# K normalised, then turned by VectorE in 32x32 blocks and ordered through DRAM, in a gated cross-attention block

### What does this kernel compute?

```python
x = x + tanh(g_xattn) * attention(layernorm(x), ctx_4096)
x = x + tanh(g_ffn)   * moe(layernorm(x))      # 3 experts, top 2 per batch

def attention(latents, context):               # both [32, 64, 512]
    kv = concatenate([context, latents], axis=1)
    q = (latents @ Wq)                         # 32 heads of 128
    k, v = (kv @ Wk), (kv @ Wv)                # 8 KV heads of 128, 4 query heads each
    q, k = rms_norm(q) * q_norm_w, rms_norm(k) * k_norm_w
    probs = softmax(q @ k.T / sqrt(128))
    return (probs @ v) reshaped @ Wo
```

### What was edited?

For all iterations but the first, TensorE no longer turns K. VectorE scales a K cell one unit later than before, in its PSUM bank, turns it there in 32x32 blocks into `k_blocks` (the former `khat`) in SBUF; SyncE stores that in a new DRAM scratch of four cells; ScalarE issues four reads that put the cell into `kT` one unit after that, and multiplies it there by the norm weights before its use. ScalarE's squares of K, which are written over `k_blocks`, now wait for the store. `kT` has another order of axes, so the score product reads K in four pieces of 32 columns. TensorE's projection of the next K or V waits for the block turn rather than for the copy of the turned bank. Rows of x2 are stored cell by cell within an iteration rather than four at once behind it. Left out below are the declarations of the scratch and the semaphores, and two thresholds that follow from the stores by cells.

```diff
         p_blocks = part(GRP)
-        kT = kT_all.rearrange("p (c b h k) -> p c b h k", c=CELLS, h=2, b=NB)
+        kT = kT_all.rearrange("p (c i b h k) -> p c i b h k", c=CELLS, i=4, h=2, b=NB)
+        k_blocks = khat_all
...
-        def k_turn(it, s):
-            if isinstance(it, int) and it == 0 and 1 <= s <= CELLS:
-                return s - 1, s - 1, k_bank(True, s - 1)
+        def first_turn(it, s):
+            return s - 1 if isinstance(it, int) and it == 0 and 1 <= s <= CELLS else None
+        def k_written(it, s):
             if s > CELLS and not is_last(it):
-                return it * CELLS + (s - 1), s - 5, k_bank(False, s - 5)
+                return it * CELLS + (s - CELLS), s - 5
             if s == 0 and not (isinstance(it, int) and it == 0):
-                return it * CELLS + 3, 3, k_bank(False, 3)
+                return it * CELLS, 3
...
-        def k_taken(it, s):
-            if isinstance(it, int) and it == 0 and 1 <= s <= CELLS:
-                return k_turn(it, s)
+        def k_read(it, s):
             if s > CELLS + 1 and not is_last(it):
-                return it * CELLS + (s - 2), s - 6, k_bank(False, s - 6)
+                return it * CELLS + (s - 5), s - 6
             if s < 2 and not (isinstance(it, int) and it == 0):
-                return it * CELLS + 2 + s, 2 + s, k_bank(False, 2 + s)
+                return it * CELLS + (s - 1), 2 + s
+            return None
+        def k_before(it, s):
+            if s > CELLS and not is_last(it):
+                return it * CELLS + (s - 1), k_bank(False, s - 5)
+            if s == 0 and not (isinstance(it, int) and it == 0):
+                return it * CELLS + 3, k_bank(False, 3)
+            return None
+        def k_weighted(it, s):
+            if s < CELLS and not (isinstance(it, int) and it == 0):
+                return it * CELLS + (s - 3), s
...
-                sp.wait_ge(x2_out, 16 * (q - 1))
+                sp.wait_ge(x2_out, 16 * CELLS * (q - 1))
...
-            def store_y(q):
-                sp.wait_ge(y_added, (q + 1) * (UNITS * ITS))
-                sp.dma_start(x2_rows[:, q * CELLS:(q + 1) * CELLS, 0:D], y[:, q % 2 * CELLS:(q % 2 + 1) * CELLS, :]).then_inc(x2_out, 16)
+            def store_y(q, c):
+                sp.wait_ge(y_added, (q + 1) * (UNITS * ITS) - CELLS + c + 1)
+                sp.dma_start(x2_rows[:, q * CELLS + c, 0:D], y[:, q % 2 * CELLS + c, :]).then_inc(x2_out, 16)
...
+            def put_k(turned, cell):
+                sp.wait_ge(k_blk, turned)
+                sp.dma_start(k_dram[cell], k_blocks).then_inc(k_out, 16)
...
+                written = k_written(it, s)
+                if written and not isinstance(written[0], int):
+                    written = sp.snap(written[0]), written[1]
...
                     put_p(turned, s % 2)
+                    if written:
+                        put_k(*written)
...
-            def iteration_loads(it, ctx=True, x=True, y_of=None):
+            def iteration_loads(it, ctx=True, x=True, y_of=None, y_to=None):
...
                         load_y(y_of, s)
+                    if y_to is not None and 2 <= s < 2 + CELLS:
+                        store_y(y_to, s - 2)
...
                 iteration_loads(it)
-            iteration_loads(ITS)
-            store_y(0)
+            iteration_loads(ITS, y_to=0)
...
                 iteration_loads(it)
-            iteration_loads(2 * ITS, y_of=2)
-            store_y(1)
+            iteration_loads(2 * ITS, y_of=2, y_to=1)
...
             iteration_loads(GATED - 1, x=False)
-            iteration_loads(GATED, ctx=False, x=False, y_of=3)
-            store_y(2)
+            iteration_loads(GATED, ctx=False, x=False, y_of=3, y_to=2)
...
                 act_e.wait_ge(k_done, n + 1)
+                if not isinstance(n, int) or n > CELLS:
+                    act_e.wait_ge(k_out, n * 16 - CELLS * 16)
...
                 last.then_inc(k_sq, 1)
+            def get_k(turned, cell):
+                act_e.wait_ge(k_out, turned * 16)
+                for j in range(4):
+                    src = k_dram[cell].rearrange("(i k) (j x) -> j k i x", i=4, j=4)
+                    act_e.dma_start(kT_all[j * 32:(j + 1) * 32, cell * 512:(cell + 1) * 512].rearrange("k (i x) -> k i x", i=4),
+                                    src[j]).then_inc(k_in, 16)
+            def weigh_k(turned, c):
+                act_e.wait_ge(k_in, turned * 64)
+                t = kT_all[:, c * 512:(c + 1) * 512]
+                nc.scalar.activation(t, t, ACT.Copy, scale=kw).then_inc(kT_set, 1)
...
                         softmax(i - 2)
+                    if k_read(it, s):
+                        get_k(*k_read(it, s))
...
                             gate_strength(it - ITS, cell_no, j, y[:, bass.ds(at, 1), :].rearrange("p a d -> p (a d)"))
+                    if k_weighted(it, s):
+                        weigh_k(*k_weighted(it, s))
...
-            def k_turned(n, c, bank):
-                dve.wait_ge(tk_done, n + 1)
-                V.tensor_scalar(kT[:, c, :, :, :].rearrange("p b h k -> p (b h k)"), bank, kw, None, ALU.mult).then_inc(kT_set, 1)
+            def first_turned(c):
+                dve.wait_ge(tk_done, c + 1)
+                V.tensor_scalar(kT_all[:, c * 512:(c + 1) * 512].rearrange("p (i x k) -> p x i k", i=4, x=2 * NB),
+                                k_bank(True, c).rearrange("p (x i k) -> p x i k", x=2 * NB, i=4), kw, None, ALU.mult).then_inc(kT_set, 1)
...
                 dve.wait_ge(k_pow, n + 1)
-                V.tensor_tensor(khat[:, :, :, :], by_pair(bank),
+                V.tensor_tensor(khat[:, :, :, :] if isinstance(n, int) and n < CELLS else by_pair(bank), by_pair(bank),
...
                                 ALU.mult).then_inc(k_set, 1)
+            def turn_kb(n, bank):
+                dve.wait_ge(k_set, n + 1)
+                turn_blocks(bank, k_blocks).then_inc(k_blk, 1)
...
                     i = it * UNITS + s
-                    new, taken = k_new(it, s), k_taken(it, s)
+                    new = k_new(it, s)
...
                         row_max(i - 2)
-                    if taken and not (start and s <= CELLS):
-                        k_turned(*taken)
...
                         ln_apply(p, xrow, xn)
+                    if k_before(it, s):
+                        scale_k(*k_before(it, s))
+                        turn_kb(*k_before(it, s))
...
                         turn_p(i - 2)
-                    if taken and start and s <= CELLS:
-                        k_turned(*taken)
+                    if first_turn(it, s) is not None:
+                        first_turned(first_turn(it, s))
...
                         k_sum(new[0])
-                    if new:
+                    if start and s < CELLS:
...
-            def turn_k(n, c, bank):
-                pe.wait_ge(k_set, n + 1)
+            def turn_k(c):
+                pe.wait_ge(k_set, c + 1)
+                bank = k_bank(True, c)
...
                 for r in range(GRP):
-                    last = mm(ps_s[:, r * HD:(r + 1) * HD], qT[:, r * P:(r + 1) * P], kT[:, c, r // 2, hh, :], start=True, stop=True)
+                    last = mm(ps_s[:, r * HD:(r + 1) * HD], qT[:, r * P:(r + 1) * P], kT[:, c, :, r // 2, hh, :], start=True, stop=True)
...
                         turn_h(0)
-                    if k_turn(it, s):
-                        turn_k(*k_turn(it, s))
+                    if first_turn(it, s) is not None:
+                        turn_k(first_turn(it, s))
...
                             pe.wait_ge(vlo_set, it * CELLS + CELLS)
+                        elif start and s == 5:
+                            pe.wait_ge(kT_set, CELLS)
                         else:
-                            pe.wait_ge(kT_set, it * CELLS + (s - 1))
+                            pe.wait_ge(k_blk, it * CELLS + (0 if s == 5 else s - 5))
...
                             pe.wait_ge(w_lo_set, it * TURNS + 4 - FIRST_LO)
-                            pe.wait_ge(kT_set, it * CELLS + 3)
+                            pe.wait_ge(k_blk, it * CELLS - 1)
```

More of the change, by code:

```diff
@@ L40, with flamingo_block @@
     ROWS += _n
-def flamingo_block(nc, x, ctx_cols, g_xattn, g_ffn, wq, wk, wv, wo, qnw, knw, gate_w, gate_b, w1, b1, w2, b2, consts, x2_dram, p_dram, q_dram, out):
+def flamingo_block(nc, x, ctx_cols, g_xattn, g_ffn, wq, wk, wv, wo, qnw, knw, gate_w, gate_b, w1, b1, w2, b2, consts, x2_dram, p_dram, q_dram, k_dram, out):
     fp32, f32r, i32 = mybir.dt.float32, mybir.dt.float32r, mybir.dt.int32
@@ L221, in flamingo_block @@
             "q_squared", "q_eps", "q_rsqrt", "qhat_set", "q_blocks_turned", "q_out", "qT_in"))
-        k_sq, k_eps, k_pow, k_set = (sem(n) for n in ("k_squared", "k_eps", "k_rsqrt", "khat_set"))
+        k_sq, k_eps, k_pow, k_set, k_blk, k_out, k_in = (sem(n) for n in ("k_squared", "k_eps", "k_rsqrt", "khat_set", "k_blocks_turned", "k_out", "kT_in"))
         vhi_set, vlo_set, kT_set = (sem(n) for n in ("v_hi_set", "v_lo_set", "kT_set"))
```

(5 more changed lines are left out.)

### What did one profiled run look like?

One profiled execution on the slowest core, in us unless ns is written; L12 is line 12 of the kernel. 1 busy time (PEld: TensorE's weight loads), 2 busy tenths in 40 slices (PEclk: granted clock), 3 DMA queues, 4 the chain that ended last, 5 costly groups with the idle time before them and its releaser, 6 DMA issues.

```text
span 1584.0 us, 32224 instructions
## 1 busy us (share of the span) xinstructions
PE 1554.0 (98%) x9356; PEld 1372.8 (87%) x9356; DVE 1182.4 (75%) x2359; ACT 900.3 (57%) x3415; POOL 660.3 (42%) x613
## 2 busy tenths in 40 slices
PE   6999999999999999999999999999999999899998
PEld 6888889889889888888988888988898887788886
DVE  5677776767778787777777777787887776787764
ACT  4555555555656555556555556656565656545443
POOL 4454444454545454444545454445454555200000
PEclk9999999999999999999999999999999999999999
DMA  5566555555565555566655555565556566411111
GB/s 188 153 199 191 160 180 169 179 172 174 171 196 173 173 174 172 170 182 194 198 179 161 184 154 179 174 192 188 171 169 187 164 204 210 140 45 44 43 48 28
DMA packets 260311, 254.56 MB, mean 161 GB/s; under 512 B 31088, under 2 KB 178800, under 8 KB 260208
## 3 DMA queue, kind: packets, MB, share of 16 engines
q1 hardware_dynamic: 240288, 218.32, 45.9%
q10 hardware_dynamic: 19920, 34.95, 6.0%
HBM read 177.08 MB, written 76.09 MB: 160 GB/s over the span
## 4 chain that ended last, share of the span: by engine, by line
PE 90%; DVE 5%; DMA 1%; POOL 1%; ACT 1%; issue 1%; SPq 0%; DVEq 0%; ACTq 0%
PE ps_kv L1562 8%; PE ps_kv L1564 8%; PE ps_kv L1563 8%; PE ps_q L1564 8%; PE ps_q L1562 8%; PE ps_q L1563 8%; PE ps_y L1564 7%; PE ps_y L1562 7%; PE ps_y L1563 7%; PE ps_s L1608 7%; PE ps_o L1562 3%; PE ps_o L1563 3%; PE ps_o L1564 3%; PE ps_kv L1582 2%; PE ps_s L1562 1%
## 5 line engine op out<-in xcount | busy, mean ns | idle before, releaser
L681 POOL TENSOR_TENSOR w_lo<-raw,w_hi 128x512 fp32r<-128x512 f32 x312 | 401.2, 1292 | 232.0 <-ACT w_hi L764 231.8
L1562 PE MATMUL ps_kv<-w_hi,kvt_hi 128*128 128x256 f32 x1024 | 295.9, 289 | 3.1 <-DVE work L1056 2.1
L676 POOL TENSOR_TENSOR ssq<-ssq,half 128x4 f32<-128x4 f32 x128 | 141.1, 1102 | 376.2 <-DVE ssq L1030 376.2
L1563 PE MATMUL ps_kv<-w_lo,kvt_hi 128*128 128x256 f32 x1024 | 290.5, 284 | 0.0
L1564 PE MATMUL ps_kv<-w_hi,kvt_lo 128*128 128x256 f32 x1024 | 290.5, 284 | 0.0
L785 ACT ACTIVATE parts<-ps_o 128x512 fp32r<-128x512 f32 x128 | 76.4, 597 | 321.8 <-PE ps_o L1564 314.9
L809 ACT ACTIVATE ps_tp<-ps_s,nmax 128x128 f32<-128x128 f32 x512 | 173.4, 339 | 84.0 <-DVE nmax L1075 83.8
L1562 PE MATMUL ps_q<-w_hi,kvt_hi 128*128 128x512 f32 x512 | 211.5, 413 | 1.4 <-DVE kvt_lo L1014 1.4
L1562 PE MATMUL ps_y<-w_hi,parts 128*128 128x512 f32 x512 | 204.2, 399 | 0.5 <-DVE parts L1051 0.5
L1564 PE MATMUL ps_y<-w_hi,parts 128*128 128x512 f32 x512 | 203.3, 397 | 0.0
L1562 PEld LDWEIGHTS ps_kv<-w_hi,kvt_hi 128*128 128x128 f32 x1024 | 197.0, 192 | 6.6 <-DVE work L1056 2.9
(11 more groups left out here) (333 smaller groups left out, 3433.1 us busy)
## 6 DMA issues: line engine op xcount, KB each, us to landing
raw<-in_L_xattn_Wq SPq DMA_DIRECT2D x128, 256.0 KB, 3.2
q_scratch<-work ACTq DMA_DIRECT2D x128, 256.0 KB, 2.4
work<-q_scratch SPq DMA_DIRECT2D x512, 64.0 KB, 2.3
raw<-in_L_xattn_Wo SPq DMA_DIRECT2D x128, 256.0 KB, 3.2
p_scratch<-work SPq DMA_DIRECT2D x128, 256.0 KB, 2.0
work<-p_scratch SPq DMA_DIRECT2D x512, 64.0 KB, 2.2
raw<-in_L_xattn_Wk SPq DMA_DIRECT2D x30, 256.0 KB, 3.1
raw<-in_L_xattn_Wv SPq DMA_DIRECT2D x30, 256.0 KB, 3.0
```

The lines of the kernel that those rows point to most:

```text
L676: pow_ = lambda out, a, n: nc.gpsimd.tensor_tensor(out, a, half[:, 0:n], ALU.pow)
L681: nc.gpsimd.tensor_tensor(piece_home(w_lo, it, j), raw_piece(it, j), as_fp32(piece_home(w_hi, it, j)), ALU.subtract).then_inc(w_lo_set, 1)
L1562: mm(out, a_hi_, b_hi_, start=k == 0, stop=False)
L1563: mm(out, a_hi_, b_lo_, start=False, stop=False)
```

### How fast was the old version?

| | before |
|---|---|
| time, median of 3 (lowest to highest) | 1587.65 us (1586.87 to 1588.52) |
| profiled execution, its own time | 1585.78 us |
| its span | 1584.0 us |
| granted TensorE clock, mean over the span | 0.997 |
| busy: TensorE, VectorE, ScalarE, GpSimd | 98%, 75%, 57%, 42% |
| DMA queue of SyncE, of ScalarE: share of 16 engines | 45.9%, 6.0% |
| DMA, mean over the span | 161 GB/s |
| chain that ended last: TensorE, VectorE, DMA | 90%, 5%, 1% |

### What was expected?

The prediction took TensorE, busy for 98% of the span, to bound the kernel where the change acts. It summed 1587.65 - 26.4 + 2 = 1563.2 us and predicted 1563 us, from 1557 to 1576, with chance 0.88 of faster.

### Faster or slower?

The kernel now needs 0.86% more time.

| | before | changed |
|---|---|---|
| time, median of 6 (lowest to highest) | 1587.95 us (1586.87 to 1588.52) | 1600.45 us (1597.12 to 1608.00) |
| profiled execution, its own time | 1585.78 us | 1597.12 us |
| its span | 1584.0 us | 1595.3 us |
| granted TensorE clock | 0.997 | 0.994 |
| chain that ended last: TensorE, VectorE, DMA, issue | 90%, 5%, 1%, 1% | 55%, 17%, 8%, 8% |

The ratio of the times is 1.0086, with a 95% interval from 1.0064 to 1.0108: slower by 0.9%, where 1.6% faster had been forecast. The six times spread over 11 us, against 1.7 us before; 17 later executions of the kernel before spread over 7 us (1583.87 to 1590.81).

A forecast was written before the change was run, and what follows sets the result against it.

The forecast's parts named there:

- Four transposes off 60 units: On TensorE's chain, removing four transposes of 0.44 us together from each of 60 units gives 26.4 us.
- VectorE turns Q later by 0.7 to 1.4 us: On VectorE, Q's turn comes later, but 3.7 us of slack before TensorE needs its bank is enough.
- ScalarE idles 2.5 us a unit: On ScalarE, this idle time fits a 0.6 us pass, four DMA issues and a K store wait of about 2.0 us.
- strongest rival: K's squares wait for the store, Q's write behind; TensorE waiting 1 us in 60 units gives 1621 us; slower: chance 0.08.
- 2 us in the sum for queues that are held: Allowance for units where the held ScalarE or SyncE queue delays a weight piece: 2 us added to the time.
- The smaller rival: On TensorE, the score product's 134.8 us slows by a tenth on K read in pieces, leaving 1575 us; no separate chance.
- 31 MB more traffic: The DMA queues get some 31 MB beside 254 MB; no time of its own in the sum.

### Why was the prediction wrong?

The main cause first. The change takes the 26 us that it promised from TensorE, and loses about 39 us again: 28 of them where ScalarE waits for a store to DRAM and for its own code, and 11 that stay open. ScalarE squares K over the buffer that the K store reads, so its squares waited for that store, 117.1 us in 45 waits, with Q's store behind them in its order. Writing the squares elsewhere brought the time from 1600.45 to 1580.39 us. ScalarE's loop had also grown from 187 to 219 instructions, and in two of its four loops each return fetched code again. With waits that are already met put ahead of those two loops, which move them and do nothing else, the time fell to 1590.82 us. Both together gave 1572.45 us, 1.05% under the kernel before (0.8 to 1.3%), against 0.9% above it as the change stands.

Each step of the forecast, and what was found (a unit is an eighth of an iteration, mostly 10.03 us where nothing disturbs it):

- Four transposes off 60 units take 26.4 us from TensorE. Right. An undisturbed iteration of the changed kernel takes 80.70 us for 82.44; 15 of them give 26.1 us.
- VectorE turns Q later by 0.7 to 1.4 us, and 3.7 us of slack ahead of TensorE's next use of that bank are enough for it. Too coarse. The slack was read between VectorE and TensorE in an undisturbed unit. With ScalarE held, the second units of iterations 9 to 11 take 10.7 to 10.8 us, with waits of TensorE of 0.4 to 0.5 us for just that turn; with the squares free they take 10.03 us again.
- ScalarE idles 2.5 us a unit, and this takes up its new pass over K, the four DMA issues and the wait for the K store. This is the step that failed. The work fits, but a wait is no work that can be put into idle time: it lasts until the store lands, which SyncE issues behind other transfers, and what it holds (Q's store) is what SyncE waits for next. SyncE's waits for Q's store rose from 12.2 us in 16 waits to 37.6 us in 48, and fell to 23.1 us in 36 with the squares free. So ScalarE waits for SyncE and SyncE for ScalarE. The forecast named this ring as its strongest rival, at 1 us in each of 60 units; it cost 20.1 us and not 60, and not in that form: most units lose nothing, and a unit that is disturbed passes the delay on.
- 2 us in the sum for queues that are held. The medians give 38.9 us in its place (26.4 + 1600.45 - 1587.95), and the profiled executions 39.5 us. Of the medians' 38.9 us, 20.1 us are the wait and 9.6 us the code when each is taken away alone, 28.0 us when both are. With both gone, iterations 1 and 8 still took 88.41 and 83.63 us for the 80.70 of an undisturbed one, and iteration 15 took 76.05 us for 73.08 before.
- The added code was in no term. In the changed kernel ScalarE stands 4.5 to 5.0 us at the starts of iterations 5 to 7 with nothing to wait for but its instructions. The Trainium skill, page "Runtime: NRT & Kernel Launch", section "Instruction fetch mechanics", says that a taken branch whose target is no longer held on the engine stops it until the code has been fetched. The trace agrees: the queue of code moved 72 blocks for 49 before, and 52 with the loops moved.
- The smaller rival, that the score product slows by a tenth on K read in four pieces. Did not happen: eight of its matmuls take 0.89 us of the chain at 446.47 us, as they did before at 805.91 us, and their busy time in all is 137.9 us for 134.8.
- 31 MB more traffic. Only a part of it can matter: with the squares elsewhere and the loops moved it is all still there, and eight iterations of fifteen take 80.70 or 80.71 us, with nothing lost. Reads of Q landed after 2.9 us in place of 2.3 us. Iteration 1, where the router weights are loaded too, took 88.41 us even then. Moving that load later took 5.2 us from it and gave 1.7 us to iteration 4, in one profile; the times of 1569.47 and 1572.45 us, at ratios of 0.9901 and 0.9895 to the kernel before, do not resolve it.
- The rows of x2 stored cell by cell, which the forecast left out. Put back alone, 1596.66 us for 1600.45, with intervals that overlap: no part of the cause that could be shown.

A part of what the stalls cost comes after them. TensorE's clock fell to its lower level of 1.2 GHz for 3.4 us at or behind its waits in iterations 1, 6, 7 and 8 of the changed kernel, and the second units of these took 11.5 to 11.9 us. The busy times of the stretch behind TensorE's wait of 2.10 us that ended at 528.56 us, engine by engine, with the granted clock, the DMA share and GB/s as the last three:

```profile
529.50:533.00 3.50, 3.50 (x14) 3.09 (x13) 3.12 (x6) 2.73 (x10) 3.37 (x4) 0.51 0.57 174
```

TensorE's timeline in it:

```profile
530.79 0.77 PE L1613 MATMUL ps_q<-w_hi,kvt_hi 128*128 128x512 f32 x1
531.36 0.63 PE L1614 MATMUL ps_q<-w_lo,kvt_hi 128*128 128x512 f32 x1
```

The projection of Q goes at 0.43 to 0.57 us a matmul there, for 0.23 us at the full clock. Four such stretches of 3.4 us at half the clock are about 7 us (4 x 1.7), which stand within the 39.5 us; this is an estimate, and the longer second units give the same to within 1 us. The Trainium skill, page "TensorE: Matmul & The Clock Gate", Part 1, says that the throttled state is the default and that activity releases it; the trace agrees in that each of these drops stands within or behind a wait of TensorE of 1.76 to 3.12 us, though with a wait of 2.88 us in iteration 5 there was none.

What stays open: why iterations 1, 8 and 15 lose 3 to 8 us with the squares elsewhere and the loops moved (in the profile with the router weights loaded later, iteration 8 lost nothing); what it is about the place of a loop that makes its returns load code; and how much a repeated load would cost the kernel before, as lengthening its loop by as many instructions brought only one gap of 3.04 us, at no cost (1588.28 us, ratio 1.0004).

### What carries over to other kernels?

When work moves off the bottleneck engine into a round trip through DRAM, ask of each buffer who reuses it while the store still reads it: a scratch output that nobody reads must not lie in a buffer that a DMA is reading. Price a wait by what stands behind it in that engine's order, and by whether the releaser waits for the same engine in turn, and not by the engine's mean idle time. And count the instructions that a change adds to a loop; a gap "issue" at a loop's return, with more loads in the instruction queue, is code being fetched, and moving the loop by some tens of instructions is a cheap test.

### What did the runs show of the hardware?

- ScalarE's loops of about 300 executed instructions (219 without the accumulator reads) returned without such a gap at iterations 2, 3 and 9 to 11 of the changed kernel. At the returns to iterations 5 to 7 three loads of 8 KB stood at the gap, which was 4.5 to 7.8 us long in three kernels; at the return to iteration 13 it was 2.2 to 3.1 us. With the same work in another place of the code those gaps were gone.
- The gap is not shorter when ScalarE comes to the branch early: with the squares free it stood 6.39 us from 517.5 us on, in the changed kernel 4.54 us from 519.1 us on, and it went on at 523.86 and 523.62 us. The returns to iterations 5 and 7 are alike: on at 440.30 and 440.45 us after 5.93 and 4.61 us, and at 608.73 and 608.77 us after 6.09 and 4.96 us.
- Two waits in a row that are already met are executed as one instruction: 44 and 80 written waits stand in the trace as 22 and 40.
